# The last head pair's projection in another order, its last two blocks beside its own attention

**Trace summary.** One profiled execution on the slowest core, in us unless ns is written; L12 is line 12 of the kernel. 1 busy time (PEld: TensorE's weight loads), 2 busy tenths in 40 slices (PEclk: granted clock), 3 DMA queues, 4 the chain that ended last, 5 costly groups with the idle time before them and its releaser, 6 DMA issues.

```text
span 1987.0 us, 51377 instructions; the slowest of 8 cores (1966.8 to 1987.0 us)
## 1 busy us (share of the span) xinstructions
PE 1756.3 (88%) x18310; PEld 1114.7 (56%) x18532; DVE 1051.6 (53%) x2064; ACT 954.2 (48%) x1709; POOL 883.9 (44%) x1011
## 2 busy tenths in 40 slices
PE   4889898866779989898999999999999999999896
PEld 2556566544557555555555555556555555555453
DVE  5555544666666544646446453566743333333277
ACT  3444444433342116555555554544355455455682
POOL 2122223645534876566566644444444444444200
PEclk9999999988889989999999999999999999999799
DMA  8677984978743453443444332343432122101035
GB/s 178 132 105 124 130 118 83 157 154 146 152 109 58 91 131 73 82 95 97 86 97 83 74 44 44 62 115 111 127 68 36 31 38 36 31 12 31 2 128 192
DMA packets 264090, 181.83 MB, mean 92 GB/s; under 512 B 210146, under 2 KB 238948, under 8 KB 263844
## 3 DMA queue, kind: packets, MB, share of 16 engines
q1 hardware_dynamic: 187540, 133.70, 27.4%
q0 software_dynamic: 76304, 44.83, 17.4%
HBM read 152.01 MB, written 41.94 MB: 98 GB/s over the span
## 4 chain that ended last, share of the span: by engine, by line
PE 62%; DVE 14%; issue 8%; ACT 6%; DMA 4%; POOL 3%; DVEq 1%; SPq 1%; ACTq 0%; POOLq 0%
PE PJ L799 37%; PE PJ L672 5%; PE U L846 4%; ACT P L1351 4%; PE S L836 4%; PE PJ L681 4%; DVE prod L1104 3%; DVE Mf L967 3%; PE RB L836 2%; PE PJ L873 2%; DVE st L898 2%; DMA xs<-x 1%; PE PJ L863 1%; DVE sd L933 1%; DVE xs L1059 1%
## 5 line engine op out<-in xcount | busy, mean ns | idle before, releaser
L799 PE MATMUL PJ<-wF,xn 128*128 128x128 bf16 (+3 forms) x6047 | 897.9, 300 | 38.2 <-DVE prod L1104 22.7
L799 PEld LDWEIGHTS PJ<-wF,xn 128*128 128x128 bf16 x6144 | 519.5, 99 | 366.7 <-issue 118.8
L1104 DVE TENSOR_TENSOR prod<-PJ,gatesf 128x512 bf16<-128x512 f32 (+3 forms) x768 | 349.4, 486 | 606.1 <-PE PJ L799 602.4
L1351 ACT ACTIVATE P<-S,bias 128x512 bf16<-128x512 f32 x512 | 324.5, 686 | 535.5 <-PE S L836 532.6
L569 POOL TENSOR_TENSOR acc<-prod 128x256 f32<-128x256 bf16 x192 | 133.9, 698 | 495.8 <-DVE prod L1104 494.9
L672 PE MATMUL PJ<-xn,wB 128*128 128x512 bf16 x972 | 244.1, 400 | 24.2 <-issue 5.9
L846 PEld LDWEIGHTS U<-va,P 128*128 128x128 bf16 x4096 | 157.7, 99 | 45.5 <-issue 14.9
L1351 ACT ACTIVATE P<-PJ,bias 128x512 bf16<-128x512 f32 x256 | 179.0, 699 | 0.0
L1351 ACT ACTIVATE P<-RB,bias 128x512 bf16<-128x512 f32 x256 | 176.8, 691 | 0.0
L846 PE MATMUL U<-va,P 128*128 128x65 bf16 x4096 | 171.2, 195 | 1.9 <-ACT P L1351 0.4
L672 PEld LDWEIGHTS PJ<-xn,wB 128*128 128x128 bf16 x1024 | 97.5, 102 | 134.2 <-issue 40.8
(11 more groups left out here) (109 smaller groups left out, 2111.9 us busy)
## 6 DMA issues: line engine op xcount, KB each, us to landing
xs<-x SPq DMA_DIRECT2D x60, 512.0 KB, 5.1
wF<-Wkv POOLq DMA_DIRECT2D x16, 1280.0 KB, 10.5
x1d<-xs SPq DMA_DIRECT2D x32, 512.0 KB, 3.9
x1s<-x1d SPq DMA_DIRECT2D x32, 512.0 KB, 3.5
y<-x1s SPq DMA_DIRECT2D x32, 512.0 KB, 2.9
wB<-Wqkv POOLq DMA_DIRECT2D x48, 256.0 KB, 9.7
wF<-Wq POOLq DMA_DIRECT2D x8, 1280.0 KB, 11.2
rd<-rst SPq DMA_DIRECT2D x64, 128.0 KB, 2.7
```

Source lines behind the costliest of these rows:

```text
L799: mm = te.matmul(ps[:, o:o + c1 - c0], xn[b][:, a * T + t * 128:a * T + (t + 1) * 128], wF[kind][:, a * 640 + c0:a * 640 + c1], start=(a = ...
L1104: v.tensor_tensor(out=prod[gc % 3][:, i % 2 * 640 + c0:i % 2 * 640 + c1].rearrange("p (e j) -> p e j", j=64), in0=ps[:, o:o + c1 - c0].rea ...
L1351: sc.activation(out=P[f % 4][hh][:, :], in_=SR[(2 * k + hh) % 4][:, :], func=AF.Exp, bias=bias[:, 2 * (p % 2) + hh:2 * (p % 2) + hh + 1], ...
```

**Timings so far.**

| what | value |
|---|---|
| median of 3 runs | 1989.41 us (1988.04 to 1989.91) |
| the profiled execution, its time | 1988.53 us |
| its span, slowest of 8 cores | 1987.0 us (1966.8 to 1987.0) |
| TensorE busy | 1756.3 us (88%) |
| VectorE busy | 1051.6 us (53%) |
| ScalarE busy | 954.2 us (48%) |
| GpSimd busy | 883.9 us (44%) |
| chain that ended last, share of TensorE | 62% |

**Computes.**

```python
x = x + retention(layernorm(x))          # first half, not touched here
h = layernorm(x)
sd_g, ss_g = gates(h)                    # top 3 of 5 experts, for each of 8 heads
q5 = (h @ Wq).reshape(b, t, H, E, DH)    # H 8, E 5, DH 64
kv = (h @ Wkv).reshape(b, t, 2, H, E, DH)
q = einsum('bthed,bthe->bhtd', q5, sd_g) # gate, sum over experts
k = einsum('bthed,bthe->bhtd', kv[:, :, 0], ss_g)
v = einsum('bthed,bthe->bhtd', kv[:, :, 1], ss_g)
attn = softmax(einsum('bhid,bhjd->bhij', q * DH ** -0.5, k))
o = einsum('bhij,bhjd->bihd', attn, v)
x = x + einsum('bthem,bthe->btm', einsum('bthd,dm->bthm', o, Wo), md)
```

**Modification.** For the last pair alone (A = 7) the groups are taken in the order k0 to k3, q0, v0 to v3, q1, q2, q3. Before its attention only 50 of the 60 projection steps are taken (none where `i % 6 == 5`); the last two groups, q2 and q3, and three empty places of 5 steps for their squares and bounds come beside the pair's own attention, one at each of its steps 0 to 13 and then at every second. Each of the four blocks of q gets a bound and a bias of its own. The attention starts when k, v, q0 and the 18 sums of the first nine groups are there, and waits for each further block of q and its bias where it begins with it. Other pairs are as they were.

```diff
--- before.py
+++ after.py
@@ -39,6 +39,29 @@
     "wF0", "wF1", "wF2", "gt", "ac", "su", "qt0", "qt1", "sq", "mx", "gm", "ga", "gd", "bc", "vo",
     "sg", "ex", "pv", "rl", "oe", "wo", "woz", "zp", "ze", "xr0", "xr1", "yv", "yo0", "yo1",
 )
+
+
+GROUPS = tuple((kind, w) for kind in range(3) for w in range(4))
+LAST = tuple((1, w) for w in range(4)) + ((0, 0),) + tuple((2, w) for w in range(4)) + ((0, 1), (0, 2), (0, 3))
+
+
+def groups(A):
+
+    return LAST if A == NPAIR - 1 else GROUPS
+
+
+def heads(A):
+
+    return [r for r, (kind, _) in enumerate(groups(A)) if kind < 2]
+
+
+def bounds(A):
+
+    return {4: A, 9: A + 1, 10: A + 2, 11: A + 3} if A == NPAIR - 1 else {7: A}
+
+
+def places(A):
+    return 15 if A == NPAIR - 1 else 12
 
 
 def make_consts():
@@ -131,10 +154,12 @@
         later = A + 1 < NPAIR
         done = 0
         for i in range(60):
-            if later:
+            if later and (A + 2 < NPAIR or i % 6 != 5):
                 step("proj", A + 1)
             while done < (i + 1) * 66 // 60:
                 step("att", A)
+                if not later and (done < 14 or done % 2 == 0):
+                    step("proj", A)
                 if A % NPF == NPF - 1 and done >= 19 and (done - 19) % 4 != 3:
                     step("out", A // NPF)
                 done += 1
@@ -142,7 +167,7 @@
                 step("prep", 1)
             if A == NPF and i % 10 != 9:
                 step("out", 0)
-        if later:
+        if A + 2 < NPAIR:
             rest("proj", A + 1)
         rest("att", A)
         if A == NPF - 2:
@@ -196,7 +221,7 @@
         gnst = sb(top, "gnst", [128, 32 * 6], F32)
         gnc = sb(top, "gnc", [128, 48], F32)
         nm = sb(top, "nm", [2, 16], F32)
-        bias = sb(top, "bias", [128, 4], F32)
+        bias = sb(top, "bias", [128, 12], F32)
         rl = sb(top, "rl", [128, 8], F32)
         sq = sb(top, "sq", [128, 512], BF16)
         acc = [sb(top, f"acc{i}", [128, 256], F32) for i in range(2)]
@@ -422,13 +447,13 @@
 
             def proj(A):
                 p = A % NPF
-                for g in range(12):
+                for g in range(places(A)):
                     for c in range(5):
-                        if c == 1 and 1 <= g <= 8:
-                            u = g - 1
+                        if c == 1 and g - 1 in heads(A):
+                            u = heads(A).index(g - 1)
                             v = A * 8 + u
-                            kind, w = u // 4, u % 4
-                            sy.wait_ge(s["su"], A * 24 + 2 * u + 2)
+                            kind, w = groups(A)[g - 1]
+                            sy.wait_ge(s["su"], A * 24 + 2 * g)
                             if w == 0:
                                 pair_free(sy, A)
                             sy.dma_start_transpose(
@@ -558,9 +583,9 @@
 
                 def expert_sum(c):
                     gc = A * 24 + c
-                    u, half = c // 2, c % 2
-                    kind, w = u // 4, u % 4
-                    v = A * 8 + u
+                    half = c % 2
+                    kind, w = groups(A)[c // 2]
+                    v = A * 8 + heads(A).index(c // 2) if kind < 2 else None
                     pr = prod[gc % 3].ap().rearrange("p (k h e j) -> p k h e j", k=2, e=EF, h=2)
                     a4, b4 = (z.ap().rearrange("p (k h j) -> p k h j", k=2, h=2) for z in acc)
                     g.wait_ge(s["gt"], A * 96 + 4 * c + 4)
@@ -605,6 +630,9 @@
                             expert_sum(2 * r)
                         yield
                 expert_sum(23)
+                for _ in range(12, places(A)):
+                    for c in range(5):
+                        yield
 
             def att(A):
                 yield
@@ -788,7 +816,7 @@
                 b = A // NPF
 
                 def chunk(r, c):
-                    kind, w = r // 4, r % 4
+                    kind, w = groups(A)[r]
                     if w == 0 and c == 0:
                         te.wait_ge(s[f"wF{kind}"], 16 * (A + 1))
                     ps = bank("gt", len(CHUNKS[c]))
@@ -801,14 +829,15 @@
                         o += c1 - c0
                     mm.then_inc(s["pj"], 1)
 
-                for r in range(12):
+                for r in range(places(A)):
                     for c in range(5):
-                        chunk(r, c)
-                        if c == 1 and 2 <= r <= 9:
-                            te.wait_ge(s["sq"], A * 8 + r - 1)
+                        if r < 12:
+                            chunk(r, c)
+                        if c == 1 and r - 2 in heads(A):
+                            te.wait_ge(s["sq"], A * 8 + heads(A).index(r - 2) + 1)
                             te.matmul(bank("mx")[:, :], e2[:, :], sq[:, :], start=True, stop=True).then_inc(s["pj"], 1)
-                        if r == 10 and c == 2:
-                            te.wait_ge(s["gd"], A + 1)
+                        if c == 2 and r - 3 in bounds(A):
+                            te.wait_ge(s["gd"], bounds(A)[r - 3] + 1)
                             te.matmul(bank("bc")[:, 0:2], two[:, 0:128], nm[:, 14:16], start=True,
                                       stop=True).then_inc(s["pj"], 1)
                         yield
@@ -816,9 +845,10 @@
             def att(A):
                 p = A % NPF
                 qt, kt_, v_ = qT[p % 2], kT[p % 2], va[p % 2]
-                te.wait_ge(s["qt0"], 64 * (A + 1))
-                te.wait_ge(s["qt1"], 64 * (A + 1))
-                te.wait_ge(s["su"], (A + 1) * 24)
+                last = A == NPAIR - 1
+                te.wait_ge(s["qt0"], 64 * A + (48 if last else 64))
+                te.wait_ge(s["qt1"], 64 * A + (32 if last else 64))
+                te.wait_ge(s["su"], A * 24 + (18 if last else 24))
                 te.wait_ge(s["vo"], A + 1)
                 if A == 0:
                     te.wait_ge(s["rec"], 240)
@@ -829,6 +859,8 @@
                 for e in range(66):
                     for f in ((e, e + 1) if e % 2 == 0 and e < 64 else ()):
                         ib, j = f // 16, f % 16
+                        if last and j == 0 and ib:
+                            te.wait_ge(s[f"qt{ib % 2}"], 16 * ((A * 8 + 4 + ib) // 2 + 1))
                         for hh in range(2):
                             si = (A * 64 + f) * 2 + hh
                             if si >= 4:
@@ -1089,13 +1121,14 @@
                 v.memset(va[p % 2].ap().rearrange("p (g j) -> p g j", j=65)[:, :, 64:65], 1.0).then_inc(s["vo"], 1)
                 if A == NPF:
                     v.wait_ge(s["gat"], 8)
-                for r in range(12):
-                    kind, w = r // 4, r % 4
+                for r in range(places(A)):
+                    kind, w = groups(A)[r] if r < 12 else (None, None)
                     for c in range(5):
-                        n, ps = next(ring)
-                        v.wait_ge(s["pj"], n)
+                        if r < 12:
+                            n, ps = next(ring)
+                            v.wait_ge(s["pj"], n)
                         o = 0
-                        for i, c0, c1 in CHUNKS[c]:
+                        for i, c0, c1 in CHUNKS[c] if r < 12 else ():
                             gc = A * 24 + 2 * r + i // 2
                             if c0 == 0 and i % 2 == 0 and gc >= 3:
                                 v.wait_ge(s["su"], gc - 2)
@@ -1106,23 +1139,34 @@
                                 in0=ps[:, o:o + c1 - c0].rearrange("p (e j) -> p e j", j=64), in1=gate,
                                 op=OP.mult).then_inc(s["gt"], 1)
                             o += c1 - c0
-                        if c == 1 and 2 <= r <= 9:
-                            u = r - 2
+                        if c == 1 and r - 2 in heads(A):
+                            u = heads(A).index(r - 2)
+                            k_, w_ = groups(A)[r - 2]
                             n, ps = next(ring)
                             v.wait_ge(s["pj"], n)
-                            v.tensor_reduce(out=nm[:, u:u + 1], in_=ps[0:2, :], axis=AX.X, op=OP.max).then_inc(s["mx"], 1)
-                            if u == 7:
-                                v.wait_ge(s["mx"], A * 8 + 8)
-                                v.tensor_reduce(out=nm[:, 8:10], in_=nm[:, 0:8].rearrange("p (q w) -> p q w", q=2),
-                                                axis=AX.X, op=OP.max).then_inc(s["gm"], 1)
-                                v.wait_ge(s["gm"], 2 * A + 1)
-                                v.tensor_tensor(out=nm[:, 10:11], in0=nm[:, 8:9], in1=nm[:, 9:10],
+                            v.tensor_reduce(out=nm[:, k_ * 4 + w_:k_ * 4 + w_ + 1], in_=ps[0:2, :], axis=AX.X,
+                                            op=OP.max).then_inc(s["mx"], 1)
+                            if r - 2 in bounds(A):
+                                v.wait_ge(s["mx"], A * 8 + u + 1)
+                                if A < NPAIR - 1:
```

(50 more changed lines are left out.)

**Outcome.** The kernel needs nearly the same time, 0.3% less.

| | before | after |
|---|---|---|
| median of 9 runs each | 1989.91 us | 1983.8 us |
| ratio, 95% interval | | 0.997 (0.9959 to 0.9981) |
| span of the profiled core (6) | 1987.0 us | 1981.2 us |
| median of the 8 cores' spans | 1981.0 us | 1973.6 us |
| TensorE busy | 1756.3 us | 1756.9 us |

The kernel became 0.3% faster, about 6 us. Two of the nine executions of each kernel fell in a slower state of the chip; the ratio leaves them out (the medians without them are 1989.41 and 1983.01 us), and so do all times of the experiments. The work is the same; where it stands is not. The windows of the profiled core after the change, cut at its own marks: first scores of the attention before the last, first scores of the last one, end of its ten projection steps, first output transpose, last exponential, end (columns as in the earlier trace rows).

A forecast was written before the change was run, and what follows sets the result against it. TensorE was taken as the limit from 1710 to 1860 us and 1888 to 1950, ScalarE for 22 us after 1866. Terms -18.7 - 4 + 13.5 + 2 = -7 gave 1982 us, range 1976 to 1989.

The forecast's parts named there:

- a sum of four terms: Whole kernel: -18.7 steps moved out, -4 wait removed, +13.5 steps back, +2 squares and bounds; sum -7 us.
- ten projection steps leave the TensorE-bound stretch: From 1710 to 1860 us: 10 of 60 projection steps leave, about 1.87 us of TensorE each, minus 18.7 us.
- the attention no longer waits for the last v sums: Start of the last attention: TensorE idles 3.93 us behind that sum, the next exponential 6.87; called minus 4 us.
- the ten steps come back in the last attention: Beside attention steps 0 to 9: ten steps with their attention take 25 us instead of 11.5, plus 13.5.
- squares and bounds between the exponentials: Last attention: three squares, bound chains and their TensorE waits now lie beside the exponentials, plus 2 us.
- The step that carried the sum: Ten projection steps moved from TensorE's stretch to beside the last attention's exponentials: only some 5 us hidden in ScalarE's stretch.
- the way to a slower kernel: In-order TensorE stands for squares, bounds and late transposes, about 3 us at each of three blocks; chance of slower 0.12.
- That way to 1995 us: After stops at three blocks, TensorE's clock falls into the output steps, 5 us more, ending near 1995 us; slower: 0.12.

**Why the prediction was right.**

The forecast of 1982 us came from a sum of four terms, -7 us, and the measured 1983.8 us lies by it. The main cause of the gain is projection work moved out of a stretch where TensorE is the limit, into the start of the last attention, where ScalarE's exponentials were the limit: with the new order but no step moved the kernel took 1989.88 us beside 1988.75 (ratio 1.0005), and the stretch from the attention before the last to the first output transpose was 178.7 us, against 173.3 with the ten steps moved and 180.6 before. That is 5.4 us of the 7.2 by which the change shortens this stretch.

Term by term, by the first exponential of the last attention and the first output transpose, with that kernel, new order and no step moved, as the one in between (single cores; the medians of the cores agree within 0.1 us). The terms do not part cleanly: two of the three later blocks' sums of squares leave the first part with the order, and the third goes with the ten steps.

| term of the sum | forecast | measured |
|---|---|---|
| ten projection steps leave the TensorE-bound stretch | -18.7 | -16.5 (145.5 to 129.0) |
| the attention no longer waits for the last v sums (measured with two sums of squares less) | -4 | -5.6 (151.1 to 145.5) |
| the ten steps come back in the last attention | +13.5 | +11.1 (33.2 to 44.3) |
| squares and bounds between the exponentials | +2 | +3.8 (29.4 to 33.2) |
| sum | -7 | -7.2 |

- The step that carried the sum held: work in a stretch that TensorE bounds costs about its own time, and beside exponentials that bound only the part that doesn't fit under them. Ten steps cost 11.1 us in the new place instead of 16.5, so 5.4 us were hidden; the forecast said some 5. Both terms were about 2 us too large, in opposite directions. The first took the busy time of the projection's line for its price (112.6 / 60.5 is 1.86 us a step, not quite the 1.87 given), but busy times of lines overlap: where that of the projection falls by 19.1 us with the steps moved (114.0 to 94.9, core 7), TensorE's whole busy time falls by 16.8 (143.15 to 126.39). The second took 25 us for ten steps with their share of attention, and they took 23.5.
- That the sum came out within 0.2 us is luck in part: each of the four terms missed by 1.6 to 2.4 us, two each way.
- That thin placing hides more was shown by halving the density. With one bound for all blocks of q, ten steps at each attention step gave a stretch of 170.1 us, and at every second step 164.3. A pair of attention steps then takes 2.88 us with a projection step, against about 2.3 without: a moved step costs 0.6 us instead of 1.1.
- The wait was priced about right by TensorE's idle time, 3.93 us. The 5.6 measured hold 0.9 us of work that left with the order and 0.7 of other waits that became shorter besides. When the last attention was made to wait for two more sums, a stop of 3.25 us cost 3.0 us of the stretch on the five cores whose clock held, and 6.3 on the three where it fell.
- The bounds were under-sized at 2 us. With them left out for three of the four blocks the stretch was 3.2 us shorter; with the new order and no step moved, two squares and three bounds come to 3.8. TensorE's largest stop between the last attention's first scores and the output steps is this one (kernel after, core 6):

```profile
1866.72 0.65 ACT L1365 ACTIVATE sq<-qT 128x512 bf16<-128x512 bf16 x1
...
1867.62 0.38 PE L838 MATMUL PJ<-sq,e 128*128 128x512 bf16 x1 [2.53 <-ACT sq L1365]
```

  ScalarE takes the square only behind the exponentials issued ahead of it, TensorE waits 2.53 us to sum it, and the scores behind that sum come late: the stops feared as the way to a slower kernel do exist, but 3 to 4 us in all.
- That way to 1995 us also had the clock falling into the output steps. It falls to half in this part (0.68 granted between 1863.9 and 1885.2 us), as it did before the change (0.50 from 1864 to 1876), and without the bounds too (0.64). Where it is low ScalarE is the limit, 19.14 of 21.3 us busy. On five of the eight cores it is back at 1.00 by the output steps; on three it is not (0.50 over their first 3 us), and these cores take 59.8 us from the first output transpose to the end of the last exponential instead of 58.4. So this way was real, but it costs 1.5 us on three cores (on one before the change) and not the 5 that were feared.
- Of the 7.2 us the whole time shows about 6. From the last exponential to the end the median core took 34.9 us before and 35.7 after, but single cores lie between 34.3 and 38.6 before the change and between 35.0 and 37.7 after it. Whether the change has a part in this is not shown.

**What to carry to other kernels.**

When two neighbouring stretches are bound by different engines, moving work across the border pays only what fits under the other engine's time: price the same work at both places, and move it as thinly as its deadline allows. A wait of the limiting engine is worth about the idle time that it makes, here 3.0 us for a stop of 3.25, as long as the clock holds; put in front of TensorE-bound work, the same stop cost 6.3 us where the clock fell. Small in-order steps that ride along, here a square and a bound for each block, count as soon as they stand between the instructions of the limiting engine.

**What the runs showed of the hardware.**

- The same stop of 3.25 us, with the last attention made to wait for two more sums, left TensorE at its full 2.4 GHz on five cores and was followed by the half clock, 1.2 GHz, on three; there two projection steps took 5.99 us instead of 3.65 and the stretch 3.3 us more. In the kernel before, the clock fell after the stop of 3.93 us, but into a part that ScalarE limited. So the fall costs by what comes behind it. The Trainium skill, "TensorE: Matmul & The Clock Gate", section "What's actually happening", says "the default state is throttled, and activity releases the throttle"; the traces agree in part: the half clock came behind stops of TensorE (0.50 from 1864 to 1876 us before, 0.72 on the mean of 12 us on core 1), but five cores kept the full clock through the same stop, and before the change TensorE stayed at half over 12 us in which it counted as busy 11.57.
- A clock at half need not come from a full stop: with ScalarE as the limit and the bounds left out, TensorE was granted 0.64 over 18 us in which it counted as busy 16.76. In the 23.3 us before, with projection steps beside the same exponentials, it held 1.00, and so it did over 24.5 us with the steps spread.
- What the half clock costs shows where TensorE is the limit behind it. From the first output transpose to the end of the last exponential the cores took 58.3 to 58.4 us, in the kernels before and after alike, where 0.99 or 1.00 was granted in the first 3 us, and 59.8 us where 0.50 was: 1.5 us.
